# The second output of the attention block's affine goes through PSUM banks instead of an SBUF tile, with a new order of the work that prepares the weights

## The chip, the core and the metric

The kernel runs on one core of one Trainium2 chip. The core has a matrix engine (TensorE, PE), a vector engine (VectorE, DVE), an activation engine (ScalarE, ACT), GpSimd (POOL) and the queue engine SyncE (SP), which here issues only transfers. They run side by side, each through its own list of instructions in order, and wait for each other by semaphores. All but GpSimd can reach PSUM, the memory of eight banks into which TensorE writes its products. The metric is the time of one execution on the device in microseconds (us); lower is better.

## What is computed

Thirty-two independent blocks of 256 rows by 512 columns (x, and a context of the same shape) go through a grouped attention-like block and then a feed-forward block in simulated FP4. Cut to what matters:

```python
# attention block: q = layernorm(x), ctx is key and value
t = einsum('oc,bcd->bod', Wt, ctx);  p = einsum('oc,bcd->bod', Wp, q);  g = einsum('oc,bcd->bod', Wg, ctx)
att = einsum('bgcd,bgcd->bg', pg, gg) * 0.125          # one number per block and group of 32 rows
u = einsum('goc,bgcd->bgod', Wz, att * tg)
v = (u - mean(u)) / sqrt(var(u) + eps) * gamma + beta   # mean and var over each group; an affine map of each row
x = x + v + ctx
# feed-forward block, with y = layernorm(x); fp4() quantises blocks of 16 along the last axis
h = silu(fp4(y) @ fp4(w_gate).T) * (fp4(y) @ fp4(w_up).T)     # 512 -> 1408, twice
x = x + fp4(h) @ fp4(w_down).T                                # 1408 -> 512
```

## The kernel before, in words

**Tiling.** A block b has 256 rows, that is two halves s = 0, 1 of 128 partitions. A step t = 2b + s is one half of one block in the feed-forward part; there are 64 steps. Each product is of split numbers, a high and a low fp16 part, three products each (high by high, low by high, high by low).

**PSUM.** Four banks are `pairs` (two pairs: gate and up), three are `work`, one is `ubank`. `pairs` pair 0 holds the feed-forward products of the first steps; pair 1 also takes the turned weights, each set in one of its two banks. In the loop, the attention part of the next block uses `work[0]` (`gram_bank`) and `work[1]` (`mixed_bank`), and `work[2]` holds the output product. For blocks 0 and 1, which are dealt with in the opening, `gram_bank` and `mixed_bank` are the two banks of pair 0.

**The attention part of a block.** SyncE transposes the split context and q (`turn_c`, `turn_q`). TensorE multiplies them (`gram`, L511), ScalarE copies that out (`gram_copy`), TensorE applies Wg (`mixed`, L523), and VectorE sums it with Wp (`sum_pg`). TensorE makes u (`u_rows`, L538: half 0 in `ubank`, half 1 in `gram_bank`). ScalarE copies it to SBUF (`copy_u`, L828) and squares it back into the same bank for the row's variance (`u_moments`, L837). TensorE averages over groups (`group_means`, `group_spread`), GpSimd works out the coefficients in small instructions (`columns`, `columns_affine`), ScalarE applies them to u (`affine`, L847) and VectorE adds x + c (`residual`, L1244), which gives x1. There is one tile `v_sb` between `affine` and `residual`, so the affine of step t waits until residual t-1 has read it. x + c is `xc`, made by GpSimd (`add_ctx`, L1757).

**The feed-forward part of a step.** VectorE takes the statistics of x1 (`x1_moments`, `x1_mean`), GpSimd the root (`root2`), VectorE normalises (`normalise2`) and quantises: `x_first` (maxima), `x_scales`, `x_y`, `x_add`, `x_back`, `x_quant` (L1187), with a mask by ScalarE (`grain_x`); ScalarE and VectorE split it (`x_hi`, `x_lo` L1386) and SyncE transposes it (`turn_x`). TensorE makes the hidden row in three groups of columns (`hidden(j, s, c)`, L561), ScalarE and VectorE gate it (`silu_group` L952, `gated` L1395), and it is quantised in the same way (`h_first` to `h_lo`), turned (`turn_h`) and multiplied by the down weights (`output`, L572). `emit` (L1404) adds x1.

**The opening.** The three weight matrices are quantised on the chip, in twelve chunks n = 0 to 11 of 1408 columns, four for each matrix m: `weight_max` (L1191) and `weight_scales` (L1194, L1423) on VectorE, `weight_y(n)` on GpSimd (L1819), a mask by ScalarE (`weight_grain`), `weight_round(n)` on VectorE (L1448, from SBUF to `work`, then L1451, back to SBUF) and `weight_q(n)` on GpSimd (L1827). A matrix's largest scale has to be known ahead of its first weight_q: `weight_rowmax(m)` on VectorE, `top_of_rows(m)` on TensorE (L610), `weight_top(m)` on VectorE (L1431), `spread_top(m)` on TensorE (L615), `weight_unit(m)` on VectorE and `scale_all(m)` on ScalarE. Then TensorE turns the chunks in 34 sets: `turn_weights(k)` (L593), `weights_hi(k)` on ScalarE (L926), `turn_again(k)` (L601 and L603, the add-back that leaves the rest) and `weights_lo(k)` on ScalarE (L932). Set k + 2 uses the same bank as set k. Sets 0 to 10 are the gate weights, 11 to 21 the up weights (chunks 4 to 7: sets 11 and 12 need weight_q(4), 13 to 15 weight_q(5), 16 to 18 weight_q(6), 19 to 21 weight_q(7)), 22 to 33 the down weights, three to a chunk.

**What sets the order.** No scheduler runs: each engine's program is written out as calls, a long hand-laid list for the opening (blocks 0 and 1, all weights and part of block 2), then `body(i)` for i = 1 to 29 in a hardware loop, once more for i = 30, and an ending. In the opening the order on TensorE, ScalarE, VectorE and GpSimd is the whole of the matter, as a call that waits holds up what stands behind it. In the loop the attention part of block i + 1 runs beside the feed-forward part of block i. The lines at which the opening's main product starts and ends on TensorE are

```python
            pe.wait_ge(x_turned, 16)
            pe.wait_ge(pg_summed, 2)
            pe.wait_ge(rowst_ready, 2)
            pe.wait_ge(w_lo_done, sets_for_group(0))
            hidden(0, 0, 0)
...
            hidden(1, 1, 2)
            output(0)
```

## Time and profile before

| | us |
|---|---|
| median of three runs | 1752.34 (1751.98 to 1753.92) |
| profiled execution, its own time | 1750.55 |
| span of its instructions | 1748.7 |
| TensorE busy | 1682.2 (96%) |
| VectorE busy | 1518.2 (87%) |
| ScalarE busy | 825.2 (47%) |
| GpSimd busy | 705.9 (40%) |
| mean granted TensorE clock | 0.994 of 2.4 GHz |

The profile is one execution, taken by the hardware. It has the busy time of every engine, the chain of waits that ended last (followed back from the last instruction, at each step to what released it), tables by stretches of time, and the single instructions in order of time with what ended the idle time before them. A busy share of 96% is an average: most of TensorE's idle time lies in the first 100 us. Spans of GpSimd are rough; what follows it is a better measure.

### The profile page before, as it was taken

The numbers are of one execution on the slowest core, as the hardware profiler recorded it, in microseconds if no ns is written. First come the engines' busy times: TensorE is split into PE (matmuls) and PEld (weight loads), VectorE is DVE, ScalarE is ACT, GpSimd is POOL, SyncE is SP. The second block draws the span as 40 slices with busy tenths as digits, with TensorE's granted clock in tenths as the row PEclk, the third lists the DMA queues.
The fourth block names the chain that finished last, engine by engine and source line by source line (L and its number), as shares of the span: only waits on it lengthen the run. The fifth ranks groups of instructions, "written<-read, shape, count | busy, mean of one in ns | idle before, by whom it ended". The sixth has DMA issues, their size and how long they took to land.

```text
span 1748.7 us, 27776 instructions
## 1 busy us (share of the span) xinstructions
PE 1682.2 (96%) x8712; PEld 919.9 (53%) x8712; DVE 1518.2 (87%) x2569; ACT 825.2 (47%) x1470; POOL 705.9 (40%) x879
## 2 busy tenths in 40 slices
PE   2789999999999999999999999999999999999997
PEld 1666555555555555555555555555555555555543
DVE  8987888889888988898888889888988898888885
ACT  3656444544445454444454444445444444455321
POOL 6865333334444333344433334444333344443210
PEclk9999999999999999999999999999999999999998
DMA  7123344343433343344433443433443434343322
GB/s 256 34 43 73 87 92 95 87 99 88 104 71 92 88 101 91 91 97 80 94 93 89 90 99 86 105 75 88 92 101 87 98 89 94 80 93 88 64 58 51
DMA packets 415094, 156.59 MB, mean 90 GB/s; under 512 B 386144, under 2 KB 387424, under 8 KB 415072
## 3 DMA queue, kind: packets, MB, share of 16 engines
q1 hardware_dynamic: 399296, 125.89, 33.7%
q10 hardware_dynamic: 15776, 30.41, 5.4%
q8 instruction: 12, 0.20, 0.0%
q14 instruction: 10, 0.08, 0.0%
HBM read 43.03 MB, written 16.78 MB: 34 GB/s over the span
## 4 chain that ended last, share of the span: by engine, by line
PE 92%; DVE 4%; DMA 1%; ACT 1%; issue 1%; SPq 0%; POOL 0%; DVEq 0%; ACTq 0%
PE pairs L561 51%; PE work L572 25%; PE work L511 4%; PE work L523 3%; PE ubank L538 2%; PE work L538 2%; PE pairs L601 1%; DMA hT_parts<-raw 1%; PE work L583 1%; DVE w_rinv L1191 0%; DVE work L1448 0%; PE pairs L511 0%; DMA raw<-in_L_ffn_w_gate 0%; DVE x_in L1209 0%; PE pairs L593 0%
## 5 line engine op out<-in xcount | busy, mean ns | idle before, releaser
L561 PE MATMUL pairs<-w_gate_hi,xT_parts 128*128 128x512 f16 (+1 forms) x1536 | 555.8, 362 | 1.8 <-DMA xT_parts<-raw 1.4
L561 PE MATMUL pairs<-w_up_hi,xT_parts 128*128 128x512 f16 (+1 forms) x1536 | 555.1, 362 | 0.0
L572 PE MATMUL work<-w_parts,hT_parts 128*128 128x512 f16 x2079 | 458.9, 379 | 1.0 <-DMA hT_parts<-raw 1.0
L572 PEld LDWEIGHTS work<-w_parts,hT_parts 128*128 128x128 f16 x2079 | 203.3, 99 | 236.3 <-issue 1.1
L561 PE MATMUL pairs<-w_up_lo,xT_parts 128*128 128x512 f16 (+1 forms) x768 | 277.7, 362 | 0.0
L561 PE MATMUL pairs<-w_gate_lo,xT_parts 128*128 128x512 f16 (+1 forms) x768 | 277.7, 362 | 0.0
L561 PEld LDWEIGHTS pairs<-w_gate_hi,xT_parts 128*128 128x128 f16 x1536 | 152.5, 99 | 163.6 <-issue 15.2
L561 PEld LDWEIGHTS pairs<-w_up_hi,xT_parts 128*128 128x128 f16 x1536 | 150.2, 98 | 146.6
L952 ACT ACTIVATE early<-pairs,w_unit 128x512 f32<-128x512 f32 (+1 forms) x192 | 124.8, 650 | 166.9 <-PE pairs L561 166.9
L861 ACT CAST raw<-hq 128x704 f16<-128x704 f32 x126 | 98.1, 779 | 180.4 <-DVE hq L1187 179.7
L1395 DVE SCALAR_TENSOR_TENSOR h<-pairs,w_unit,early 128x512 f32<-128x512 f32 (+1 forms) x192 | 135.0, 703 | 41.8 <-ACT early L952 36.5
L903 ACT ACTIVATE wm<-h 128x1408 bf16<-128x1408 f32 (+1 forms) x64 | 86.9, 1359 | 165.1 <-DVE h L1170 165.1
L1757 POOL TENSOR_TENSOR xc<-x_in,c_in 128x512 f32<-128x512 f32 x64 | 88.8, 1388 | 176.7 <-DVE x L1244 176.7
L1806 POOL TENSOR_TENSOR ln_rs<-ln_mv,eps_col 128x1 f32<-128x1 f32 x64 | 59.2, 924 | 215.4 <-DVE ln_mv L1252 215.4
L1781 POOL TENSOR_TENSOR att<-rowst,grp 128x2 f32<-128x2 f32 x32 | 13.9, 435 | 281.3 <-DVE grp L1231 281.3
L1187 DVE SCALAR_TENSOR_TENSOR hq<-h,h_unit 128x704 f32<-128x704 f32 (+1 forms) x128 | 111.0, 888 | 5.5
L561 PEld LDWEIGHTS pairs<-w_gate_lo,xT_parts 128*128 128x128 f16 x768 | 75.0, 98 | 77.1
L561 PEld LDWEIGHTS pairs<-w_up_lo,xT_parts 128*128 128x128 f16 x768 | 75.0, 98 | 77.1
L1335 DVE TENSOR_TENSOR raw<-hq,raw 128x704 f16<-128x704 f32 x126 | 109.3, 888 | 1.5
L1191 DVE TENSOR_REDUCE h_amax<-h 128x88 f32<-128x1408 f32 (+1 forms) x65 | 103.8, 1597 | 2.2
L1170 DVE SCALAR_TENSOR_TENSOR h<-h,h_rinv 128x1408 f32<-128x1408 f32 (+1 forms) x65 | 103.9, 1599 | 0.1
L1183 DVE SCALAR_TENSOR_TENSOR h<-wm,h 128x1408 f32<-128x1408 bf16 (+1 forms) x64 | 102.4, 1602 | 1.1
(188 smaller groups left out, 2799.1 us busy)
## 6 DMA issues: line engine op xcount, KB each, us to landing
out<-raw SPq DMA_DIRECT2D x64, 256.0 KB, 2.1
c_in<-in_ctx ACTq DMA_DIRECT2D x29, 512.0 KB, 3.8
x_in<-in_x ACTq DMA_DIRECT2D x29, 512.0 KB, 5.2
raw<-in_L_ffn_w_down SPq DMA_DIRECT2D x2, 1408.0 KB, 8.7
raw<-in_L_ffn_w_gate SPq DMA_DIRECT2D x2, 1280.0 KB, 8.2
w_parts<-in_L_ffn_w_up SPq DMA_DIRECT2D x2, 1280.0 KB, 9.1
x_in<-in_x SPq DMA_DIRECT2D x3, 512.0 KB, 4.0
c_in<-in_ctx SPq DMA_DIRECT2D x3, 512.0 KB, 4.6
```

The costliest lines, as they stand in the source:

```text
L561: mm = pe.matmul(pairs[:, pair, n, 0:b - a], xT[s][part][:, k, :], w1[n][wpart][:, k, a:b], start=(k == 0 and part == 0 and wpart == 0), s ...
L572: mm = pe.matmul(obank[:, :], hT[part][:, k, :], w2[wpart][:, k, :], start=(k == 0 and part == 0 and wpart == 0), stop=(k == KH - 1 and pa ...
L861: nc.scalar.copy(hq_parts[:, 0, a:b], hq[:, a:b]).then_inc(h_hi_done, 1)
L903: nc.scalar.activation(m, y, ACT.Abs, scale=GRAIN).then_inc(done, 1)
L952: nc.scalar.activation(silu[:, (s + c) % 2, 0:b - a], pairs[:, pair_of(j, s, c), 0, 0:b - a], ACT.Silu, scale=w_unit[:, 0:1]).then_inc(sil ...
L1170: nc.vector.scalar_tensor_tensor(out=blocks(y), in0=blocks(src), scalar=SNAP_BELOW, in1=over_block(rinv), op0=ALU.mult, op1=ALU.mult).then ...
L1183: nc.vector.scalar_tensor_tensor(out=y, in0=m, scalar=GRAIN, in1=y, op0=ALU.max, op1=ALU.subtract).then_inc(done, 1)
L1187: nc.vector.scalar_tensor_tensor(out=blocks(q_out), in0=blocks(y), scalar=-factor, in1=over_block(scale), op0=ALU.mult, op1=ALU.mult).then ...
L1191: nc.vector.tensor_reduce(dst, blocks(src), AX_X, ALU.max, apply_absolute_value=True).then_inc(done, 1)
L1335: nc.vector.tensor_tensor(hq_parts[:, 1, a:b], hq[:, a:b], hq_parts[:, 0, a:b], ALU.subtract).then_inc(h_lo_done, 1)
L1395: nc.vector.scalar_tensor_tensor(out=h[:, a:b], in0=pairs[:, pair_of(j, s, c), 1, 0:b - a], scalar=w_unit[:, 1:2], in1=silu[:, (s + c) % 2 ...
L1757: nc.gpsimd.tensor_tensor(xc[:, s, :], x_in[:, s, :], c_in[:, s, :], ALU.add).then_inc(xc_ready, 1)
```

## The change

`v_sb` goes. `affine(b, s)` writes v into a bank, `v_bank(b, s)`: half 1 into `gram_bank(b)`, half 0 into `mixed_bank(b)`; both are free by then. `residual` reads it there, with `xc` from SBUF as its second input. As the two halves have a bank each, the affine doesn't wait for the residual before it any more. TensorE, which writes these banks next, now waits for the residuals: `gram(b)` for both of the block before, `mixed(b)` for the first of them, and in the opening hidden(0, 0, 0) and hidden(1, 1, 0) (in whose banks v of blocks 0 and 1 stands) for both of theirs. In the loop's body nothing changes place.

The opening's lists on TensorE, ScalarE, VectorE and GpSimd are written in a new order; the calls are the same. SyncE's isn't changed. The diff, with the lists cut:

```diff
-        v_sb = sb("v_sb", [P, D])
...
+        def v_bank(b, s):
+            return gram_bank(b) if s else mixed_bank(b)
...
             def gram(b):
-                at_least(pe, rowst_ready, HT * b)
+                at_least(pe, x1_ready, HT * b)
...
             def mixed(b):
-                at_least(pe, pg_summed, HT * b)
+                at_least(pe, x1_ready, HT * (b - 1) + 1)
...
             pe.wait_ge(pg_summed, 2)
-            pe.wait_ge(rowst_ready, 2)
+            pe.wait_ge(x1_ready, 2)
...
             pe.wait_ge(pg_summed, 4)
-            pe.wait_ge(rowst_ready, 4)
+            pe.wait_ge(x1_ready, 4)
...
             def affine(b, s):
                 act.wait_ge(aff_steps, 9 * b + 9)
-                at_least(act, x1_ready, t)
-                nc.scalar.activation(v_sb[:, :], u_sb[:, s, :], ACT.Identity, bias=att[:, 10, s:s + 1],
+                nc.scalar.activation(v_bank(b, s), u_sb[:, s, :], ACT.Identity, bias=att[:, 10, s:s + 1],
                                      scale=att[:, 8, s:s + 1]).then_inc(v_ready, 1)
...
-            def residual(t, s):
+            def residual(t, s, b):
...
-                nc.vector.tensor_tensor(x1[:, t % 4, :], v_sb[:, :], xc[:, s, :], ALU.add).then_inc(x1_ready, 1)
+                nc.vector.tensor_tensor(x1[:, t % 4, :], v_bank(b, s), xc[:, s, :], ALU.add).then_inc(x1_ready, 1)
```

What the lists say where the prediction speaks of them, beyond the rows below:

- ScalarE before: `ctx_hi(0); weight_grain(1); q_hi(0); ctx_fit_lo(0); scale_all(0)`. After: `ctx_hi(0); q_hi(0); scale_all(0); ctx_fit_lo(0)`.
- ScalarE before: `weights_hi(3); u_moments(0, 0); weights_lo(2); copy_u(0, 1); u_moments(0, 1)`, and `weights_hi(9); scale_all(1); affine(0, 1)`. After: `u_moments(0, 0); weights_lo(3); weights_hi(4); copy_u(0, 1); weights_hi(5); u_moments(0, 1)`, and `affine(0, 1); weights_hi(10); scale_all(1)`.
- GpSimd before: `weight_y(2); ctx_lo(0, 0); ctx_lo(0, 1)`. After: `weight_y(2); weight_y(3); ctx_lo(0, 0); ctx_lo(0, 1)`.
- TensorE, between gram(1) and hidden(1, 1, 0): before the turns and add-backs up to set 31, with the attention part spread among them; after `turn_weights(24); mixed(1); unit_read(2); u_rows(1, 0); turn_again(23); u_rows(1, 1); group_means(1)`, then `group_spread(1)` after set 24, and only the sets up to 27. Sets 30 to 33 stand together behind hidden(1, 1, 1).
- VectorE, at the end of the opening: before `h_units(1, 1); x1_moments(3); x1_mean(3); h_y(1); emit(0, 0, 0)`, after `x1_mean(3); emit(0, 0, 0); h_y(1); h_units(1, 1)`.
- VectorE around weight_round(4): before it stands ahead of `copy_group(0)` and `variance(0)`, after behind both.

**VectorE, the first chunk's rounding and the context's power.** The rows run from the largest of the gate weights' scales (L1427 before, L1428 after) to the context's reciprocal (`c_norm`, L1219 and L1220); L1448 and L1451 (L1449 and L1452 after) are the two halves of a weight_round, L1209 (L1210) is normalise1. Before:

```order
L1427 TENSOR_REDUCE w_max<-w_scale 128x1
L1209 TENSOR_SCALAR x_in<-x_in,ln_mv,ln_rs 128x512
L1457 TENSOR_TENSOR wuT_lo<-pairs,wuT_hi 128x512
L1431 TENSOR_REDUCE w_top<-ubank 1x1
L1191 TENSOR_REDUCE w_rinv<-w_parts 128x88
L1209 TENSOR_SCALAR x_in<-x_in,ln_mv,ln_rs 128x512
L1175 TENSOR_SCALAR w_pow<-ubank 128x1
L1437 RECIPROCAL w_pow<-w_pow 128x1
L1438 TENSOR_SCALAR w_unit<-w_pow 128x1
L1441 TENSOR_SCALAR w_gain<-w_pow 128x1
L1175 TENSOR_SCALAR c_norm<-c_norm 128x2
L1219 RECIPROCAL c_norm<-c_norm 128x2
```
and after:

```order
L1458 TENSOR_TENSOR wuT_lo<-pairs,wuT_hi 128x512
L1428 TENSOR_REDUCE w_max<-w_scale 128x1
L1192 TENSOR_REDUCE w_rinv<-w_parts 128x88
L1449 SCALAR_TENSOR_TENSOR work<-wm,raw 128x1408
L1452 SCALAR_TENSOR_TENSOR raw<-wm,work 128x1408
L1176 TENSOR_SCALAR c_norm<-c_norm 128x2
L1220 RECIPROCAL c_norm<-c_norm 128x2
L1210 TENSOR_SCALAR x_in<-x_in,ln_mv,ln_rs 128x512
```
The rounding of chunk 0 has moved ahead of the context's power, and both normalise1 behind it.

**VectorE, the end of x of step 0.** `xn<-xm,xn` are x_add and x_back (L1179 and L1183 before, L1180 and L1184 after), `xq` is x_quant, `w_top` is weight_top(2). Before:

```order
L1427 TENSOR_REDUCE w_max<-w_scale 128x1
L1252 BN_AGGR ln_mv<-ln_st 128x2
L1179 SCALAR_TENSOR_TENSOR xn<-xm,xn 128x512
L1183 SCALAR_TENSOR_TENSOR xn<-xm,xn 128x512
L1187 SCALAR_TENSOR_TENSOR xq<-xn,x_scale 128x512
L1258 TENSOR_SCALAR xn<-x,ln_mv,ln_rs 128x512
L1431 TENSOR_REDUCE w_top<-ubank 1x1
L1386 TENSOR_TENSOR raw<-xq,raw 128x512
```
and after:

```order
L1449 SCALAR_TENSOR_TENSOR work<-wm,w_parts 128x1408
L1452 SCALAR_TENSOR_TENSOR w_parts<-wm,work 128x1408
L1428 TENSOR_REDUCE w_max<-w_scale 128x1
L1180 SCALAR_TENSOR_TENSOR xn<-xm,xn 128x512
L1249 BN_STATS ln_st<-x 128x6
L1449 SCALAR_TENSOR_TENSOR work<-wm,w_parts 128x1408
L1452 SCALAR_TENSOR_TENSOR w_parts<-wm,work 128x1408
L1184 SCALAR_TENSOR_TENSOR xn<-xm,xn 128x512
L1188 SCALAR_TENSOR_TENSOR xq<-xn,x_scale 128x512
L1432 TENSOR_REDUCE w_top<-ubank 1x1
```
The rounding of chunk 7 now lies between x_add and x_back and that of chunk 6 ahead of x_add; weight_top(2) follows x_quant directly.

**TensorE, ahead of the first hidden product.** L610 and L615 (L612 and L617 after) are top_of_rows(2) and spread_top(2), `ident` with `w_parts` is a turn (L593, L595) or the first part of an add-back (L601, L603), `minus_ident` its last. Before:

```order
L615 MATMUL ubank<-w_top,ones_row 128x1
L593 MATMUL pairs<-ident,w_parts 128x128 x8
L601 MATMUL pairs<-ident,w_parts 128x128 x4
L603 MATMUL pairs<-w_up_hi,minus_ident 128x512
L601 MATMUL pairs<-ident,w_parts 128x128 x4
L603 MATMUL pairs<-w_up_hi,minus_ident 128x512
L561 MATMUL pairs<-w_gate_hi,xT_parts 128x512
```
and after:

```order
L617 MATMUL ubank<-w_top,ones_row 128x1
L595 MATMUL pairs<-ident,w_parts 128x128 x4
L603 MATMUL pairs<-ident,w_parts 128x128 x4
L605 MATMUL pairs<-w_up_hi,minus_ident 128x512
L603 MATMUL pairs<-ident,w_parts 128x128 x4
L605 MATMUL pairs<-w_up_hi,minus_ident 128x512
L595 MATMUL pairs<-ident,w_parts 128x128 x8
L603 MATMUL pairs<-ident,w_parts 128x128 x4
L605 MATMUL pairs<-w_up_hi,minus_ident 128x512
L563 MATMUL pairs<-w_gate_hi,xT_parts 128x512
```
After spread_top(2) come now the turns of sets 18 to 20 and the add-backs of 17 to 19, where there were the turns of 17 and 18 and their add-backs.

## Rows read from the trace of the kernel before

**Rows 1.** Chain of waits that ended last: start us, us, what.

```profile
164.12 7.12 PE work L572 x33
...
186.21 6.85 DMA hT_parts<-raw
193.11 7.30 PE work L572 x33
...
243.56 7.14 PE work L572 x33
```

**Rows 2.** Table by stretches: stretch, its length, busy us of the engines.

```profile
80.00:100.00 20.00, 13.78 (x85) 11.22 (x85) 16.20 (x22) 10.07 (x18) 12.01 (x10) 0.83 0.04 9
100.00:120.00 20.00, 19.00 (x116) 12.06 (x116) 16.19 (x17) 12.67 (x19) 18.60 (x9) 1.00 0.41 85
120.00:140.00 20.00, 19.17 (x138) 16.20 (x136) 16.65 (x22) 15.19 (x32) 10.58 (x4) 1.00 0.00 1
140.00:160.00 20.00, 19.07 (x118) 12.61 (x119) 14.81 (x30) 14.37 (x26) 13.56 (x23) 1.00 0.24 56
```

**Rows 3.** VectorE and GpSimd in order of time: start us, us, instruction.

```profile
34.42 2.58 POOL L1827 TENSOR_TENSOR raw<-raw,w_scale 128x1408 f32<-128x1408 f32 x1
...
82.59 2.77 POOL L1827 TENSOR_TENSOR w_parts<-w_parts,w_scale 128x1408 f32<-128x1408 f32 x1
...
105.44 3.97 POOL L1819 TENSOR_TENSOR raw<-raw,w_rinv 128x1408 f32<-128x1408 f32 x1
...
35.02 3.48 DVE L1448 SCALAR_TENSOR_TENSOR work<-wm,raw 128x1408 f32<-128x1408 bf16 x1
...
83.00 2.91 DVE L1244 TENSOR_TENSOR x<-v_sb,xc 128x512 f32<-128x512 f32 x1
...
108.55 0.74 DVE L1395 SCALAR_TENSOR_TENSOR h<-pairs,w_unit,early 128x512 f32<-128x512 f32 x1
```

**Rows 4.** In order of time: a rounding that isn't blocked; one set on TensorE.

```profile
28.26 1.62 DVE L1448 SCALAR_TENSOR_TENSOR work<-wm,raw 128x1408 f32<-128x1408 bf16 x1
29.91 1.62 DVE L1451 SCALAR_TENSOR_TENSOR raw<-wm,work 128x1408 f32<-128x1408 bf16 x1
...
122.80 0.60 PE L593 MATMUL pairs<-ident,raw 128*128 128x128 f32 x4
...
124.35 2.78 PE L511 MATMUL pairs<-qT,cT 128*128 128x256 f16 x24
```

**Rows 5.** Single lines: residual and affine over the whole span; one square into PSUM.

```profile
L1244 DVE TENSOR_TENSOR x<-v_sb,xc x64: 678/683/2912, 68.7 to 1669.2; 128x512 f32 x58, 128x512 f32<-128x512 f32 x6
...
L847 ACT ACTIVATE v_sb<-u_sb,att x64: 798/814/819, 64.3 to 1660.3; 128x512 f32<-128x512 f32 x64
...
54.01 0.69 ACT L837 ACTIVATE ubank<-u_sb,rowst 128x512 f32<-128x512 f32 x1
```

**Rows 6.** One pass of the loop: second residual, and the next gram.

```profile
1216.42 0.68 DVE L1244 TENSOR_TENSOR x<-v_sb,xc 128x512 f32 x1
...
1228.30 2.78 PE L511 MATMUL work<-qT,cT 128*128 128x256 f16 x24
```

**Rows 7.** The first half of the opening, in order of time.

```profile
24.16 2.46 DVE L1175 TENSOR_SCALAR c_norm<-c_norm 128x2 uint32<-128x2 uint32 x1
...
33.67 2.05 SPq L409 DMA_TRANSPOSE cT<-c_parts  x1
...
40.69 4.30 PE L511 MATMUL pairs<-qT,cT 128*128 128x256 f16 x24 [1.66 <-DMA qT<-q_parts]
...
61.82 1.61 DVE L1448 SCALAR_TENSOR_TENSOR work<-wm,w_parts 128x1408 f32<-128x1408 bf16 x1
```

**Rows 8.** The end of x of step 0 on VectorE; the first hidden product.

```profile
91.49 0.69 DVE L1187 SCALAR_TENSOR_TENSOR xq<-xn,x_scale 128x512 f32<-128x512 f32 x1
...
97.28 0.69 DVE L1386 TENSOR_TENSOR raw<-xq,raw 128x512 f16<-128x512 f32 x1 [3.49 <-ACT raw L855]
...
102.05 0.38 PE L561 MATMUL pairs<-w_gate_hi,xT_parts 128*128 128x512 f16 x1
```

**Rows 9.** First pass of the loop on VectorE: the wait ahead of sum_pg.

```profile
180.89 0.43 DVE L1225 SCALAR_TENSOR_TENSOR work<-work,wp 128x256 f32<-128x256 f32 x1 [2.00 <-PE work L523]
```

More of the change, by code:

```diff
@@ L1489, in _ @@
             ln1_moments(1, 0)
+            weight_max(2, 1)
             weight_rowmax(1)
-            weight_round(4)
+            ctx_power(1)
+            weight_scales(2, 0)
             copy_group(0)
-            ctx_power(1)
-            weight_max(2, 1)
             variance(0)
             ln1_moments(1, 1)
+            weight_round(4)
             weight_top(1)
-            weight_round(5)
-            weight_scales(2, 0)
-            residual(0, 0)
+            residual(0, 0, 0)
+            ln1_means(1)
@@ L1501, in _ @@
+            weight_max(2, 2)
             weight_unit(1)
             x1_moments(0)
+            weight_max(2, 3)
             x1_mean(0)
-            weight_max(2, 2)
-            weight_round(6)
-            weight_max(2, 3)
+            weight_scales(2, 1)
             normalise2(0)
-            ln1_means(1)
-            residual(1, 1)
             x_first(0)
             x_scales(0)
-            weight_scales(2, 1)
             x_y(0)
+            weight_round(5)
+            residual(1, 1, 0)
@@ L1528, in _ @@
+            normalise1(1, 0)
+            x_first(1)
+            normalise1(1, 1)
             gated(0, 0, 0)
-            weight_round(9)
-            gated(0, 0, 1)
-            x_first(1)
             x_scales(1)
             x_y(1)
-            ln1_moments(2, 0)
+            gated(0, 0, 1)
+            weight_round(9)
+            x_add(1)
             gated(0, 0, 2)
             h_first(0)
+            ln1_moments(2, 0)
             h_scales(0, 0)
-            x_add(1)
+            h_units(0, 0)
@@ L1539, in _ @@
+            h_y(0)
+            ln1_moments(2, 1)
+            sum_pg(1, 0)
+            ln1_means(2)
             x_back(1)
+            weight_round(10)
+            sum_pg(1, 1)
             x_quant(1)
-            h_y(0)
-            weight_round(10)
-            weight_round(11)
-            sum_pg(1, 0)
-            sum_pg(1, 1)
             copy_group(1)
-            ln1_moments(2, 1)
-            ln1_means(2)
             x_lo(1)
+            variance(1)
+            residual(2, 0, 1)
+            residual(3, 1, 1)
@@ L1550, in _ @@
+            x1_moments(2)
             h_snap_add(0)
             h_snap_back(0)
-            variance(1)
-            h_units(0, 0)
+            x1_mean(2)
             h_quant(0, 0)
             h_quant(0, 1)
-            residual(2, 0)
-            x1_moments(2)
-            x1_mean(2)
+            gated(1, 1, 0)
+            ctx_power(2)
+            weight_round(11)
+            normalise2(2)
+            x_first(2)
             normalise1(2, 0)
-            residual(3, 1)
-            normalise2(2)
@@ L1836, in _ @@
             weight_y(2)
+            weight_y(3)
             ctx_lo(0, 0)
@@ L1851, in _ @@
             columns_affine(0)
-            weight_y(6)
-            weight_y(7)
+            weight_q(3)
+            weight_y(8)
             root2(0)
```

259 lines of the change are left out of this document (127 added, 132 removed).

## The prediction

> **What bounds the kernel now.** I read the chain of waits first. From 155 us on it is TensorE almost without a break: the output product of step 0 ends at 164.12 + 7.12 = 171.24 us, and from then on one pass of the loop follows the other every 50.4 us (193.11 to 243.56) [rows 1]. The one DMA in the chain, at 186.21, ends where TensorE would have come anyway (0.18 us of idle time). So the time is 171.24 us of opening, call its end E, plus a loop and tail in which TensorE is the bound. Then the table by stretches: at 80 to 100 us TensorE is busy 13.8 of 20 us at a granted clock of 0.83, at 140 to 160 us it is busy 19.1 [rows 2]. What can be won or lost lies before 102 us, where the first `hidden` starts [rows 8]; call that moment T0. Behind it E follows at a distance of 69.2 us, nearly all work.
>
> **The edit in the loop: nothing.** The residual reads v from a bank instead of SBUF. Its row is 683 ns in the median [rows 5]; the nearest row with one PSUM input, `gated`, has 744 [rows 3]. Two a pass cost VectorE -0.0 to +0.12 us. The affine is 814 ns into SBUF, and the nearest ScalarE row into PSUM has 692 [rows 5]: 0 to 0.24 us less a pass. Neither is on the chain. The new waits: `gram` of the next block waits for both residuals. In the pass shown the second one starts at 1216.42 and the bank is asked for at 1228.30, 11 us later [rows 6]. `mixed` asks for an older one. I take 0, and keep -1 to +2 us for all 30 passes; TensorE doesn't wait for any of it. The order in the loop isn't changed.
>
> **The edit in the opening: a lock is avoided.** The residual of 83.00 us took 2.91 us instead of 0.68: GpSimd's instruction of 82.59 ends at 85.36, and only then does the residual run [rows 3]. `gated` with one input in PSUM ran its usual 0.74 us in the middle of GpSimd's row of 105.44 [rows 3]. So the two residuals of block 0 no longer lose 1.1 and 2.2 us. The Trainium skill, "SBUF — State Buffer", section "Who interferes with whom", says that a VectorE instruction with two SBUF inputs contends with a GpSimd instruction that reads SBUF and that the loser fully blocks, one with at most one SBUF input doesn't. The rows agree. What stays as it was: `weight_round`'s first half reads two tiles of SBUF and took 3.48 us from 35.02 on, until GpSimd's row of 34.42 was over [rows 3]. `x_y`, `x_add`, `x_back` and `x_quant` read two as well, so I let them wait in the same way.
>
> **The new order, walked.** Durations of the trace: a `weight_round` is 1.62 us twice on VectorE, only the first half able to block [rows 4]; a `weight_q` is 2.58 us on GpSimd [rows 3], and a `weight_y` I put at the same 2.6; one set of weights is 1.55 us of TensorE (122.80 to 124.35, a turn of 0.44 and an add-back of 1.11) [rows 4].
>
> (A) Up to gram(0). Before, `ctx_power(0)` was issued at 24.16 and sat 2.46 us behind `weight_y(2)` [rows 7]. Now `weight_round(0)` stands ahead of it. It can start when its mask is made, at about 23.0, and holds GpSimd off for 1.6 us, so `weight_y(2)` ends at 27.9 and `ctx_power(0)` at 28.0. `weight_y(3)` follows at once now, to 30.5, so the first normalise1 waits for that, the first half of `ctx_lo` ends at 32.2, and the second normalise1 waits until 33.5. ScalarE's `q_hi` (1.0), `scale_all` (0.5) and `ctx_fit_lo` (1.3) come after it: 36.8. SyncE issued the transposition of c at 33.67 and TensorE began gram(0) at 40.69 [rows 7]; now about 36.8 and 43.8. **+3.1 us.**
>
> (B) Up to weight_round(4). Between gram(0) and the last statistics, ScalarE and TensorE now carry sets 1 to 4, each a handshake of turn, copy, add-back, copy. I get the second `copy_u` at 60.3 and the statistics at 62.7. VectorE has `copy_group` and `variance` ahead of `weight_round(4)` now, which therefore starts at about 66.5 and ends at 69.8. Before, `weight_round(5)` began at 61.82 [rows 7]: one round more was done by 65.1. What is done earlier in exchange (weight_scales(2,0)) is 1.5 us. **About 6.5 us behind on VectorE.** The scale of the up weights follows: ScalarE's `scale_all(1)` now stands behind set 10, which needs weight_q(3), so it comes at 79, and weight_q(4) runs 79.2 to 81.9.
>
> (C) From 69.8 to x_quant(0) VectorE has about 22.5 us of work: rounds 5 to 7 9.7, two weight_max 3.1, weight_scales(2,1) 1.5, two residuals 1.3, the statistics of three rows 1.7, the unit and the row maximum 0.9, and of block 0's first x the normalising 0.5, maximum and scales 1.1, and y, add, back, quant at 0.69 each [rows 8] 2.7. The stalls: 1.3 for the last raw half, whose load starts when set 5 is done (about 64); `x_y` 2.3 behind weight_q(4); then the same thing three times, since each round releases a weight_q of 2.6 us that the next instruction with two SBUF inputs runs into: round 6 behind q(5) 2.0, `x_add` behind q(6) 2.2, `x_back` behind q(7) 2.6, and 0.7 behind add_ctx. Sum 22.5 + 11.1 = 33.6: x_quant(0) ends at 103.5. Before, it began at 91.49, and `x_lo(0)` at 97.28 after waiting 3.49 us for ScalarE [rows 8].
>
> (D) T0. `weight_top(2)` stands right behind x_quant(0), and TensorE has spread_top(2) in its order ahead of sets 17 and 18, set 19 and the turn of 20. So it stands still until 103.9, then does three sets (4.7 us) with about 1 us of handshakes: T0 at 109.5. ScalarE is held in the same way, by `x_hi(0)`. Before 102.05 [rows 8]: **+7.4 us.**
>
> (E) From T0 to E: 69.2 before. Set 19 and a turn are done ahead of it now: -2.0. hidden(1,1,0) now waits for both residuals of block 1. From gram(1) that is a chain of 18 us: gram and its copy 3.5, mixed 1.8, u_rows (in between the add-back of set 23), sum_pg behind VectorE's round 10, group_means, GpSimd's columns, group_spread, 2.8 for the affine columns, two affines 1.5, a residual 0.7. TensorE has about 15.6 us of work beside it: +2.4. The last four sets now stand together ahead of hidden(1,1,2), with the last copy uncovered: +0.7. Of the 1.0 + 0.8 + 0.9 us of idle time in the stretches up to 160 us [rows 2] I count 1.5 as gone, because ScalarE's and VectorE's work is less crowded: -1.5. Sum -0.4: E = 109.5 + 68.8 = 178.3, **+7.1 us.**
>
> (F) The first pass. emit(0) stands ahead of h_y(1) now. Before, h_y(1) was done when E came; now it starts only after E and the emit (0.75 us), and it and its mask come some 2 us later after E. VectorE waits 2.00 us for TensorE at 180.89 [rows 9], so it is just hidden; if that cover is short it costs up to 2 us. I take 0.
>
> **Sum.** The profiled execution's own time is 1750.55 us (span 1748.7, 1.85 around it); plus 7.1 is 1757.7. It stands 1.8 below the median of the three runs shown, 1752.34; on the median that gives 1759.4, and I say 1759.
>
> **Rivals.** (1) *Faster.* VectorE bounds 20 to 100 us. If the delays of A and B are swallowed (the race for the lock goes to VectorE where I gave it to GpSimd, as it can when both ask within 0.1 us), what stays is the gain: 3.3 us of residual, 3.49 us of waiting for ScalarE at 97.28 [rows 8] and less work behind T0, less 2.4 for the new wait: -4.4, 1748 us. For it speaks that VectorE has round 7 behind it at T0; against it, that weight_q always starts on the release of a round. (2) *The same.* Half of C's stalls fall away (two of the weight_q overlaps with rows that don't block): T0 +3 to +4, and the 1.5 us of D's handshakes lie under the turns: E +0 to +3.5, 1752 to 1756 us. (3) *Slower still.* TensorE stands still for some 6 us before spread_top(2), and the clock falls as at 80 to 100 us (0.83) [rows 2]: the three sets of D take nearly double, +3, and the turn of q for gram(1), which comes a little after its earliest moment, waits for GpSimd too: +1 to +3, 1763 to 1766 us. It decides only if the idle stretch ends less than four sets before T0. (4) *The edit isn't what it says*: the residual from the bank still blocks. Then 3 us more in the opening, 1762 us.
>
> **How the numbers follow.** A measurement here can tell 0.2%, 3.5 us, from no change. My forecast (E +3.5 to +9.5) 0.42, rival 3 0.09, rival 4 0.04: slower 0.55. Rival 2 0.25: the same. Rival 1 0.20: faster. The range reaches down to most of rival 1 and up over rival 3: 1748 to 1766. The likeliest case's own range is 1755 to 1762.
>
> **What would show it.** In the changed profile: gram(0) at 43 to 45 us (A); weight_round(4) starting at 65 to 68 (B); x_quant(0) ending at 102 to 105 with weight_q rows overlapping blocked VectorE rows (C); the first `hidden` at 108 to 111 with the small product of spread_top(2) a few us ahead of it (D); hidden(1,1,0) with an idle stretch of 1 to 2 us before it that a residual ends (E); output(1) 21.8 to 22 us after E (F); residual rows of 0.68 to 0.75 us in the opening, none longer; a pass of 50.3 us. T0 at or below 103 would make the prediction wrong at A to C; a pass that is not 50.3 us would make it wrong in the loop.

## The result, and the profile after

| | before | after |
|---|---|---|
| median | 1751.93 us (1750.60 to 1753.92, 10 runs) | 1755.64 us (1752.99 to 1756.57, 10 runs) |
| profiled execution, own time / span | 1750.55 / 1748.7 | 1756.30 / 1754.5 |
| TensorE busy | 1682.2 | 1686.4 |
| first `hidden` starts (T0) | 102.05 | 102.17 |
| `output(0)` ends (E) | 171.24 | 177.44 |

The ratio is 1.0019, 95% interval 1.0011 to 1.0027: slower by 3.7 us at the median, just about the 0.2% that I called the limit. Forecast were +7 and 1759. The sign was right, and 1755.64 lies in the range; the size, and the places, were not.

Chain of waits of the kernel after (start us, us, what), against [rows 1]:

```profile
102.33 5.18 PE pairs L563 x24
...
132.25 0.70 ACT u_sb L830 x2
133.28 0.82 ACT pairs L839 x2
...
142.16 1.39 ACT pairs L848 x2
144.01 0.94 PE pairs L603 x6
145.11 5.19 PE pairs L563 x24
...
170.31 7.14 PE work L574 x33
```

Table by stretches of after, against [rows 2]:

```profile
80.00:100.00 20.00, 17.46 (x130) 14.28 (x129) 19.39 (x20) 15.81 (x27) 18.23 (x11) 1.00 0.01 3
100.00:120.00 20.00, 19.32 (x113) 11.42 (x111) 17.27 (x13) 11.23 (x17) 18.18 (x10) 1.00 0.34 64
120.00:140.00 20.00, 16.46 (x97) 14.08 (x95) 14.59 (x28) 9.99 (x23) 8.28 (x14) 0.85 0.20 58
140.00:160.00 20.00, 18.26 (x105) 11.21 (x103) 15.81 (x17) 14.66 (x25) 10.23 (x9) 0.98 0.03 10
```

At 80 to 100 us TensorE has 17.46 us of work at full clock, where before it had 13.78 at 0.83. At 120 to 140 us it is the other way round: 16.46 at 0.85 against 19.17 at 1.00. So nothing is lost up to T0 and all of it between T0 and E, most of it at 120 to 145 us. TensorE there, in order of time (start us, us, instruction, idle time ahead of it and who ended it):

```profile
134.48 0.56 PE L548 MATMUL ubank<-rowst,gmean 128*128 128x6 f32 x2 [2.27 <-ACT rowst L842]
134.95 1.09 PE L595 MATMUL pairs<-ident,raw 128*128 128x128 f32 x4
135.83 1.49 PE L603 MATMUL pairs<-ident,raw 128*128 128x128 f32 x6
...
137.72 2.05 PE L603 MATMUL pairs<-ident,raw 128*128 128x128 f32 x8
...
142.31 0.52 PE L595 MATMUL pairs<-ident,raw 128*128 128x128 f32 x3 [1.25 <-ACT w_parts L933]
142.67 1.06 PE L603 MATMUL pairs<-ident,raw 128*128 128x128 f32 x8
```

`group_means(1)` waits 2.27 us for the statistics of u. What follows runs at half speed: the same eight products of an add-back take 2.05 us at 137.72 and 1.06 at 142.67. From T0 to E TensorE is busy 68.64 us and idle 6.64; before it was busy 66.43 (with set 19 and a turn more in it) and idle 2.76.

The opening in after, VectorE, against [rows 8] and the residual of [rows 3]:

```profile
78.89 0.69 DVE L1171 SCALAR_TENSOR_TENSOR xn<-xn,x_rinv 128x512 f32<-128x512 f32 x1
79.50 1.63 DVE L1449 SCALAR_TENSOR_TENSOR work<-wm,w_parts 128x1408 f32<-128x1408 bf16 x1
81.16 1.62 DVE L1452 SCALAR_TENSOR_TENSOR w_parts<-wm,work 128x1408 f32<-128x1408 bf16 x1
82.70 0.68 DVE L1245 TENSOR_TENSOR x<-pairs,xc 128x512 f32<-128x512 f32 x1
83.30 2.25 DVE L1449 SCALAR_TENSOR_TENSOR work<-wm,w_parts 128x1408 f32<-128x1408 bf16 x1
...
87.55 0.99 DVE L1180 SCALAR_TENSOR_TENSOR xn<-xm,xn 128x512 f32<-128x512 bf16 x1
...
89.07 3.41 DVE L1449 SCALAR_TENSOR_TENSOR work<-wm,w_parts 128x1408 f32<-128x1408 bf16 x1
...
94.77 0.69 DVE L1188 SCALAR_TENSOR_TENSOR xq<-xn,x_scale 128x512 f32<-128x512 f32 x1
```

and GpSimd's row beside it, three weight_q in one:

```profile
81.47 9.52 POOL L1828 TENSOR_TENSOR w_parts<-w_parts,w_scale 128x1408 f32<-128x1408 f32 x3 [4.89 <-ACT w_scale L940]
```

The residual at 82.70 runs its 0.68 us in the middle of GpSimd's row. The blocked time (what the rows take above their unblocked 1.62 or 0.68 us) is 0.63 (2.25 for 1.62) + 0.31 + 1.79 = 2.7 us, and x_quant(0) ends at 95.5.

The edit over the whole span, against [rows 5]:

```profile
L1245 DVE TENSOR_TENSOR x<-work,xc x60: 676/681/684, 205.8 to 1675.6; 128x512 f32 x58, 128x512 f32<-128x512 f32 x2
...
L1245 DVE TENSOR_TENSOR x<-pairs,xc x4: 669/686/692, 70.3 to 143.6; 128x512 f32<-128x512 f32 x4
```

### The profile page after: what moved, and what is told of

Same layout as the page of the kernel before. It is cut to its first block, busy times and chain, and to the rows that moved or that the text cites. A ratio compares the mean times of both kernels' runs of the same rounds, so it can differ in the third digit from the quotient of the medians.

```text
span 1754.5 us, 27713 instructions
## 1 busy us (share of the span) xinstructions
PE 1686.4 (96%) x8712; PEld 921.7 (53%) x8712; DVE 1521.6 (87%) x2569; ACT 824.1 (47%) x1470; POOL 702.8 (40%) x879
## 4 chain that ended last, share of the span: by engine, by line
PE 92%; DVE 3%; ACT 2%; DMA 1%; issue 1%; POOL 1%; SPq 1%; DVEq 0%; ACTq 0%; POOLq 0%
PE pairs L563 51%; PE work L574 25%; PE work L513 4%; PE work L525 3%; PE ubank L540 2%; PE work L540 2%; PE pairs L603 1%; DMA hT_parts<-raw 1%; DMA early<-in_L_xattn_Wz 1%; PE work L585 0%; PE pairs L595 0%; PE pairs L513 0%; DVE work L1449 0%; PE pairs L605 0%; POOL w_parts L1828 0%
## 5 line engine op out<-in xcount | busy, mean ns | idle before, releaser
L1184 DVE SCALAR_TENSOR_TENSOR h<-wm,h 128x1408 f32<-128x1408 bf16 (+1 forms) x64 | 102.4, 1601 | 1.1
```

What stands on the lines that cost most here:

```text
L1184: nc.vector.scalar_tensor_tensor(out=y, in0=m, scalar=GRAIN, in1=y, op0=ALU.max, op1=ALU.subtract).then_inc(done, 1)
```

## The experiments

All times are medians with the ratio to the kernel before and its 95% interval. T0, E and the busy and idle time of TensorE between them are read from one profiled execution each; from one execution to another E alone moves by 2 us and more (e7 and e9, alike up to there, have 170.67 and 168.76), so the medians decide and the profile says where. "First half" is all of the four engines' lists up to gram(1), "second half" what is behind it.

| run | first half, second half | v of block 0 / of block 1 | median | ratio | T0 | T0 to E | busy + idle | clock |
|---|---|---|---|---|---|---|---|---|
| before | old, old | SBUF / SBUF | 1751.9 | 1 | 102.1 | 69.2 | 66.4 + 2.8 | 1.00 |
| after | new, new | bank / bank | 1755.64 | 1.0019 | 102.2 | 75.3 | 68.6 + 6.6 | 0.95 |
| e1 | old, old | bank / bank | 1758.02 | 1.0041 [1.0027, 1.0055] | 99.0 | 79.6 | 69.5 + 10.1 | 0.94 |
| e2 | new, new | SBUF / SBUF | 1765.77 | 1.0080 [1.0066, 1.0094] | 109.3 | 76.7 | 68.7 + 8.0 | 0.96 |
| e3 | new, old | bank / bank | 1757.45 | 1.0031 [1.0019, 1.0044] | 102.1 | 75.5 | 66.4 + 9.1 | 0.95 |
| e4 | old, new | bank / bank | 1756.30 | 1.0027 [1.0017, 1.0037] | 98.0 | 78.1 | 69.6 + 8.5 | 0.98 |
| e5 | new, new, with filler | bank / bank | 1755.52 | 1.0022 [1.0012, 1.0033] | 101.9 | 71.7 | 67.6 (2.1 of it filler) + 4.1 | 1.00 |
| e6 | new, new, one add-back moved | bank / bank | 1755.85 | 1.0023 [1.0014, 1.0033] | 102.4 | 73.3 | 67.2 + 6.0 | 0.98 |
| e7 | old, old | bank / SBUF, the loop SBUF too | 1749.45 | 0.9989 [0.9980, 0.9998] | 97.9 | 72.8 | 68.3 + 4.5 | 0.98 |
| e8 | new, new | bank, step 1 SBUF / bank | 1760.00 | 1.0053 [1.0039, 1.0067] | 107.8 | 71.8 | 65.7 + 6.1 | 1.00 |
| e9 | old, old | bank / SBUF | 1749.47 | 0.9989 [0.9980, 0.9998] | 99.1 | 69.7 | 66.4 + 3.2 | 1.00 |
| e10 | new, old | bank / SBUF | 1748.23 | 0.9982 [0.9973, 0.9991] | 100.7 | 67.4 | 64.6 + 2.8 | 1.00 |
| e11 | new, new | bank / SBUF | 1756.49 | 1.0030 [1.0019, 1.0042] | 102.3 | 74.3 | 67.3 + 7.0 | 0.98 |
| e12 | new, new, scale_all(1) earlier | bank / bank | 1762.37 | 1.0060 [1.0046, 1.0073] | 107.9 | 71.7 | 65.7 + 6.1 | 1.00 |

The last column is the granted clock between T0 and E, as a share of full speed. The new first half does set 19 and a turn ahead of T0, which is 66.4 - 64.6 = 1.9 us less work behind it. With the new second half the same products take 65.7 us at full clock (e8 and e12) and not 64.6; what is busy above that is the lower clock.

### The edit alone, the order alone

e1 has the functions of the changed kernel and the old lists:

```diff
-            pe.wait_ge(rowst_ready, 4)
+            pe.wait_ge(x1_ready, 4)
             pe.wait_ge(x_turned, 32)
             hidden(1, 1, 0)
```

> The change's edit alone: v through the PSUM banks and the new waits on the residuals, with the opening's four lists in the order of before. Theory Q (the second part of the new order costs, TensorE idle and at half clock at 132 to 141 us): here the order is the old one, so the only cost is that hidden(1,1,0) now waits for residual(3,1). In the trace of before that row started at 151.93 and hidden(1,1,0) at 146.40, so TensorE would stand still about 5 us there, some of it given back because sets 32 and 33 wait less: 1755 to 1757 us. The two blocked residuals (83.00 and 68.75) become 0.7 us, worth 0 to -2 us at the first hidden. Rival W (the edit is free, the order is what costs): 1750 to 1752 us. Rival L (the loop itself changed): a pass differs from 50.3 us.

e2 is the reverse: the new lists with `v_sb` and the old waits.

```diff
-                nc.vector.tensor_tensor(x1[:, t % 4, :], v_bank(b, s), xc[:, s, :], ALU.add).then_inc(x1_ready, 1)
+                nc.vector.tensor_tensor(x1[:, t % 4, :], v_sb[:, :], xc[:, s, :], ALU.add).then_inc(x1_ready, 1)
```

> The new order alone: v_sb, its waits and the old waits of hidden, gram and mixed, with the new lists. Theory Q: the order costs what the change costs, since the trace of after shows hidden(1,1,0) starting on the last add-back and not on a residual: 1754 to 1757 us. Rival W2 (the new waits cost, the order is good): 1749 to 1752 us. The residual of step 1 should be blocked for up to 2 us again, which costs 0 to 1 us.

Either part alone is worse than both together: 0.41%, 0.80% and 0.19% slower than before. In e1 T0 comes 3.0 us earlier, the gain of the free residual, and then TensorE stands still ahead of hidden(1,1,0), for 6.89 us where I had expected 5. The profile names no releaser, but VectorE's second residual of block 1 ends at 150.64, just ahead of the start, and e9, without this wait, has no such stretch. TensorE then starts at half speed (0.58 instead of 0.38):

```profile
150.75 0.58 PE L563 MATMUL pairs<-w_gate_hi,xT_parts 128*128 128x512 f16 x1 [6.89 <-issue]
```

e2 was my largest miss. On VectorE:

```profile
82.05 1.42 DVE L1244 TENSOR_TENSOR x<-v_sb,xc 128x512 f32<-128x512 f32 x1
83.39 4.02 DVE L1448 SCALAR_TENSOR_TENSOR work<-wm,w_parts 128x1408 f32<-128x1408 bf16 x1
...
89.41 2.93 DVE L1179 SCALAR_TENSOR_TENSOR xn<-xm,xn 128x512 f32<-128x512 bf16 x1
...
97.25 2.96 DVE L1187 SCALAR_TENSOR_TENSOR xq<-xn,x_scale 128x512 f32<-128x512 f32 x1
```

The residual itself loses 0.74 us, what comes after it 7.4 (2.40 + 2.25 + 0.48 + 2.27). TensorE waits 4.80 us for weight_top(2) and T0 is 109.31: the very picture and moment that I had forecast for the changed kernel.

### Halves of the order

e3 takes the old lists behind gram(1), e4 the old ones ahead of it; all of v in banks. The edit of e3, with the calls drawn together in a line each:

```diff
 gram(1)
-turn_weights(24); mixed(1); unit_read(2); u_rows(1, 0); turn_again(23); u_rows(1, 1); group_means(1)
+turn_again(23); turn_weights(24); mixed(1); turn_weights(25); turn_again(24); unit_read(2); u_rows(1, 0)
```

> The change with the new order up to gram(1) and the old order from gram(1) on (the mask of chunk 10 just ahead of gram_copy(1), x_add(1) where the new order has it). Theory Q: the first part of the new order is no worse (first hidden at 102.3 in both traces, with two turns and an add-back more done), the second part costs; but the old second part has hidden(1,1,0) ahead of where x1 of block 1 is ready and stands still for it: 1752 to 1756 us, less than the edit alone by 1 to 2 us. My prediction's theory P (the first part costs, by locks): as slow as the change or slower, 1756 to 1759 us.

> The change with the old order up to gram(1) and the new order from there. Theory Q: it has all of the cost of the second part and lacks the 2 us of sets done early: 1756 to 1759 us. Theory P (first part costs): 1750 to 1753 us.

With the edit, both second halves cost 75 to 80 us. In the old one the wait is long (6.26 us idle ahead of hidden(1,1,0) in e3), in the new one it is short but the order itself is dear. e4 came out in theory Q's range, e3 above it and in that of theory P, though not for P's reason, as its T0 is that of after. This alone doesn't say whether the wait or the order is to blame; e9 to e11 do.

### Block 1 through SBUF: the wait taken away

What the banks give at T0 is block 0's residual; what they take is the wait for block 1's. So in e7 only block 0's v goes through the banks, in e9 block 0's and the loop's, and hidden(1,1,0) waits for `rowst_ready` as before. Both have the old order. The new function of e9, and its wait against that of e1:

```diff
+        def v_in_sbuf(b, s):
+            return isinstance(b, int) and b == 1
...
         def v_bank(b, s):
+            if v_in_sbuf(b, s):
+                return v_sb[:, :]
...
-            pe.wait_ge(x1_ready, 4)
+            pe.wait_ge(rowst_ready, 4)
             pe.wait_ge(x_turned, 32)
             hidden(1, 1, 0)
```

> The old order, v of block 0 through the banks, v of block 1 and of the loop through v_sb as before, with the old waits for them (gram(1) and hidden(0,0,0) wait for the two residuals of block 0). Theory W (the loss of the edit in the old order lies all in the wait of hidden(1,1,0) for block 1's residuals, the gain all in block 0): T0 at 99.0 as with the edit alone, then 69.2 to 70.2 us to E as before: E at 168.2 to 169.2, 1748.5 to 1750 us, faster than both kernels. Rival V (behind T0 VectorE is the limit, and an earlier T0 is given back by 120 us): E at 170.5 to 171.3, 1751 to 1752 us.

> As the run with block 0 alone through the banks, but the loop (blocks 2 to 31) through the banks too; only block 1 goes through v_sb. Theory W: the opening as there, E at 168.2 to 169.2. The loop edit by itself is the difference between the two runs: I expect 0 (-1 to +1 us) for 30 passes, as predicted.

e7 gave 1749.45 us (0.9989 [0.9980, 0.9998]), e9 1749.47: both faster than before, by some 2 us, and equal to each other. So the edit in the 30 passes is worth nothing that these runs can tell, and the loss of e1 was the wait of hidden(1,1,0): without it T0 to E is 69.7 us instead of 79.6, in e9. There E is 2.5 us early, of the 2.9 by which T0 is. e7's profile gave back far more: T0 97.87, 4.2 us early, but E 170.67, 0.6 early, which is rival V's range and not theory W's. At 106 us TensorE waits 2.24 us for ScalarE's copy there (1.12 in e9), and products at the lower clock follow (0.98 from T0 to E, 1.00 in e9). Its median is W's all the same.

The same with the new first half (e10) and with both new halves (e11):

> The new order up to gram(1) (exclusive), the old one from there on; only block 1's v through v_sb, so hidden(1,1,0) doesn't wait for its residuals. Against the run with the same two halves and all of v in the banks (E at 177.5, 1757.5 us) only the new wait of hidden(1,1,0) is gone. Theory W (that wait costs the 5 to 7 us, by an idle stretch of TensorE that a residual ends and the lower clock behind it): T0 at 102.2, no idle stretch over 1 us ahead of hidden(1,1,0), T0 to E 68 to 70 us, E at 170 to 172, 1750.5 to 1752.5 us. Rival O (the old second part isn't fit for the new first one, wait or no wait): E at 174 or later, 1755 us or more.

> The changed kernel, new order throughout, with one thing undone: block 1's v goes through v_sb, and hidden(1,1,0) doesn't wait for its residuals. Theory N (the new second half costs its 5 to 6 us by its order: block 1's attention in one piece, with the idle stretch ahead of group_means(1) and fewer sets done by hidden(1,1,0); the wait for the residuals is served by then): T0 at 102.2, T0 to E 74.5 to 76, 1755 to 1756.5 us, as the changed kernel. Rival W2 (the wait costs in the new order too): T0 to E at 72 or less, 1752 to 1753.5 us.

T0 to E, TensorE's columns first: e10,

```profile
100.66:168.01 67.35, 64.55 (x394) 42.88 (x393) 55.65 (x79) 43.09 (x77) 41.72 (x37) 1.00 0.33 66
```

e11,

```profile
102.32:176.62 74.30, 67.30 (x394) 44.13 (x393) 54.69 (x72) 43.03 (x77) 40.61 (x37) 0.98 0.31 60
```

and after:

```profile
102.17:177.45 75.28, 68.64 (x394) 45.42 (x393) 58.40 (x74) 43.03 (x77) 42.15 (x38) 0.95 0.30 59
```

With the same first half the four combinations are: old second half without the wait 67.4 us, with it 75.5 (e3); new second half without it 74.3, with it 75.3. The medians, in the same order: 1748.2, 1757.5, 1756.5, 1755.6. So in the old second half the wait costs 8 us (6.3 idle, 1.9 at the lower clock), 9 by the medians. In the new one no cost can be told: the idle time is 7.0 us without it and 6.6 with it, the difference of 1 us is the clock, and the medians lie the other way round. The new second half without the wait costs 7 us, 8 by the medians. Not all of the 7 is its order at work: e8 and e12 have after's second half, wait included, at full clock,

```profile
107.75:179.50 71.75, 65.67 (x394) 42.75 (x393) 51.64 (x72) 43.00 (x77) 38.32 (x36) 1.00 0.32 62
```

which is 4.4 us above e10 (3.3 idle, 1.1 busy). The rest, up to 3.5 us in after's profile, is there in some executions only. By the medians the order that serves the wait is nearly as dear as the wait. e10 is the best version: 3.5 us faster than before, 7.4 than after, and better than theory W's own range by 2.3. Its gram(1) waits 0.69 us for VectorE's `gated`, so more at T0 would not be worth its full size.

### TensorE's idle stretch and its clock

e5 puts nine products that nobody reads into the idle stretch ahead of group_means(1); e6 moves the add-back of set 24 there.

```diff
             u_rows(1, 1)
+            pe.wait_ge(rowst_ready, 3)
+            for _ in range(9):
+                pe.matmul(ubank[:, :], minus_ident[:, :], w1[0][0][:, 0, 0:512], start=True, stop=True)
             group_means(1)
```

> The changed kernel with nine idle products (128x512, fp16, into ubank, whose content nobody reads before group_means overwrites it) on TensorE right ahead of group_means(1), behind the wait for the rows' third statistic: they lie in the 2.27 us idle stretch. Theory C (the lower clock of 134.5 to 141 us, after the idle stretch, costs 2 to 3 us of the 75.1 us from T0 to E): the turn and add-back behind it run at 1.05 us instead of 2.05, E comes 2 to 3 us earlier, 1752.5 to 1754 us. Theory D (the chain of block 1's attention is the limit, TensorE's clock only fills what would be idle): the idle time ahead of hidden(1,1,0) grows by what is won, 1755 to 1756.5 us.

> The changed kernel with the add-back of set 24 (1.1 us of TensorE's own work) ahead of group_means(1) instead of behind the turn of 25, so that it lies in the 2.27 us idle stretch. Idle ahead of group_means(1) 1.2 us or less. If that keeps the clock at 1.00 in 134 to 141 us, hidden(1,1,0) starts some 2 to 3 us earlier, E 174.5 to 175.5 in the profile; by what the run with idle products gave (E 3.8 us earlier, the median 0.1), the median comes to 1754.5 to 1755.7 us, as two thirds of such a gain were given back behind E, where VectorE isn't earlier.

e5, TensorE in order of time:

```profile
130.96 2.12 PE L726 MATMUL ubank<-w_gate_hi,minus_ident 128*128 128x512 f16 x9
133.39 0.36 PE L548 MATMUL ubank<-rowst,gmean 128*128 128x6 f32 x2 [0.31 <-ACT rowst L845]
...
135.50 1.14 PE L603 MATMUL pairs<-ident,raw 128*128 128x128 f32 x8
...
141.19 0.38 PE L563 MATMUL pairs<-w_gate_hi,xT_parts 128*128 128x512 f16 x1
```

The add-back takes 1.14 us instead of 2.05. From group_means(1) to hidden(1,1,0) it is 7.8 us (133.39 to 141.19) instead of 10.5 (134.48 to 144.94). That looks as if the idle stretch had brought the lower clock and the nine products had kept it away. Other profiles speak against it. e8 has no filler and the same 2.27 us of idle time, and yet its add-back takes 1.14 us too:

```profile
139.21 0.36 PE L554 MATMUL ubank<-rowst,gmean 128*128 128x6 f32 x2 [2.27 <-ACT rowst L848]
...
141.32 1.14 PE L609 MATMUL pairs<-ident,raw 128*128 128x128 f32 x8
```

So it is in e12 (139.35, 141.46) and in e4 (135.74, 137.86). In e2 and e11 the lower clock follows the same stretch, and in e6 it follows 1.44 + 0.77 us of idle time, but for less long than in after. One profile of e5 at full clock can't show, then, that the products kept it there.

The medians agree with that: e5 has 1755.52 (1.0022 [1.0012, 1.0033]), 0.1 us from that of after and outside theory C's range, though in its own profile E is 3.8 us early (173.68; 1.1 of it was there ahead of group_means(1)). The clock differs between executions of after, too: over the whole span two of its ten have a mean of 0.996 and took 1753.0 us, the other eight have 0.993 to 0.995 and took 1755.0 to 1756.6. In e5's profile output(2) waits 1.14 us for a transfer (218.25 against 220.68 in after), and in the ending, at 1687.50, a wait for x of 2.43 us (1.51 in after) is followed by a stretch at clock 0.79. e6: 9.3 us from group_means(1) to hidden(1,1,0), E 175.68, median 1755.85 (1.0023 [1.0014, 1.0033]), no gain. Shown is that TensorE's products at 134 us run at either clock and what this costs there (2.7 us); what decides it, whether filler helps, and why e5's ending gave its gain back stay open.

### The residual in the opening, and who has the lock

e8 is the changed kernel with the v of step 1 alone in SBUF:

```diff
+        def v_in_sbuf(b, s):
+            return isinstance(b, int) and b == 0 and s == 1
```

> The changed kernel (new order, banks) with one thing undone: v of step 1 goes through v_sb. So one VectorE instruction of 0.68 us, at about 82 us, reads two SBUF tiles again. Theory T (VectorE and GpSimd take the lock in turns; while three weight_q stand in a row, one more VectorE instruction that needs it costs a whole weight_q, 2.6 us, and shifts the later ones too): x_quant(0) ends at 99 to 100.5 instead of 95.5, TensorE stands still over 4 us before spread_top(2), T0 at 108 to 109.5, 1761 to 1766 us, as with the order alone. Rival S (the cost of a blocked residual is its own wait, 0.7 to 2.2 us): T0 at 103 to 104.5, 1756 to 1758 us.

1760.0 us (1.0053 [1.0039, 1.0067]), T0 at 107.75, x_quant(0) ended at 99.6. VectorE:

```profile
81.46 1.41 DVE L1251 TENSOR_TENSOR x<-v_sb,xc 128x512 f32<-128x512 f32 x1
82.80 4.01 DVE L1455 SCALAR_TENSOR_TENSOR work<-wm,w_parts 128x1408 f32<-128x1408 bf16 x1
...
96.66 2.96 DVE L1194 SCALAR_TENSOR_TENSOR xq<-xn,x_scale 128x512 f32<-128x512 f32 x1
```

One instruction of 0.68 us that needs the second SBUF input is worth 5.6 us at T0. At E it is 2.1 us in these two profiles, as e8's has no stretch at the lower clock behind T0 and that of after has; the medians differ by 4.4, and e8's lies 1 us below theory T's range (TensorE waited 3.66 us ahead of spread_top(2), not over 4). The mechanism of theory T held: after weight_q(4) the residual takes its turn, then weight_q(5) takes its own, and round 6 waits for the whole of it (2.4 us), where in after it waited 0.63. In e8 weight_q(4) starts at 79.06, 2.4 us earlier than in after, but that isn't the cause: in e5, e6, e10 and e11, with the residual from the bank, it starts at 79.33 to 79.63, round 6 waits 0.1 us, and T0 is 100.7 to 102.4.

e12 tests the same without the residual: `scale_all(1)` four calls earlier on ScalarE, into an idle stretch, so that GpSimd starts weight_q(4) at 75.87 instead of 81.47.

```diff
             weights_lo(7)
+            scale_all(1)
             weights_lo(8)
...
             weights_hi(10)
-            scale_all(1)
```

> The changed kernel with one call moved on ScalarE: scale_all(1) five calls earlier, where ScalarE stands idle from 76.2 to 78.3 us. GpSimd idles 4.89 us before weight_q(4) (81.47), so weight_q(4) can start at 76.7. Theory G (in the changed kernel GpSimd is one chunk behind: each weight_q starts when the first half of the next weight_round gives the lock back and lies under the second half, which doesn't need it; that is why the stalls are 2.7 us and not 11.1. With weight_q(4) early, each weight_q starts only when its own round is complete, and the next first half runs into it, as I had forecast for the change): GpSimd is earlier by 4.8 us at weight_q(4), and yet round 6's and x_add's or round 7's rows are blocked for 2 us and more, x_quant(0) ends at 98.5 to 100.5 instead of 95.5, T0 at 105 to 107.5, 1758 to 1761 us. Rival E (an earlier weight_q is simply earlier, and VectorE loses at most what it loses now): x_quant(0) ends at 95.9 or before, T0 at 102.5 or before, 1754 to 1756 us.

1762.37 us (1.0060 [1.0046, 1.0073]): 6.7 us slower than after, by starting a waiting engine earlier. (The profiled execution is the fastest of the five, 1759.31, 3.0 above that of after.) GpSimd,

```profile
75.87 2.72 POOL L1828 TENSOR_TENSOR w_parts<-w_parts,w_scale 128x1408 f32<-128x1408 f32 x1 [0.68 <-ACT w_scale L940]
83.09 2.59 POOL L1828 TENSOR_TENSOR w_parts<-w_parts,w_scale 128x1408 f32<-128x1408 f32 x1 [4.49 <-DVE w_parts L1452]
88.96 2.59 POOL L1828 TENSOR_TENSOR w_parts<-w_parts,w_scale 128x1408 f32<-128x1408 f32 x1 [3.29 <-DVE w_parts L1452]
```

and VectorE beside it:

```profile
76.90 1.73 DVE L1195 TENSOR_SCALAR x_scale<-x_amax 128x32 f32<-128x32 f32 x1
...
83.46 3.70 DVE L1449 SCALAR_TENSOR_TENSOR work<-wm,w_parts 128x1408 f32<-128x1408 bf16 x1
...
89.16 2.94 DVE L1180 SCALAR_TENSOR_TENSOR xn<-xm,xn 128x512 f32<-128x512 bf16 x1
...
97.02 2.96 DVE L1188 SCALAR_TENSOR_TENSOR xq<-xn,x_scale 128x512 f32<-128x512 f32 x1
```

Each weight_q now waits for its own round (the releaser is L1452, the round's second half), starts as that ends, and the next instruction that needs the lock runs into all of it: 2.08, 2.26 and 2.27 us. With 1.55 for the `x_scale` row and 0.48 for round 7 VectorE is blocked for 8.6 us. x_quant(0) ends at 99.98, TensorE waits 4.50 us ahead of spread_top(2) and T0 is 107.89, 0.4 later than the expectation's end, the lower clock being in it.

## Why the prediction was right and wrong, step by step

**The loop, 0: right.** Residual 0.681 us against 0.683, affine 0.774 against 0.814; from E to the end of the span 1577.1 us after, 1577.5 before; e7 and e9 differ by nothing.

**The lock avoided by the residual: right, and rival 4 is out.** All 64 residuals take 0.67 to 0.69 us. What this gives was undersold: 3 us at T0 in the old order (e1), 7 in the new one (e2 against after), in single profiles. Its own wait is the smaller part; the larger is that it no longer hands the lock on.

**(A) right.** ctx_power sat 1.63 us (26.02 to 27.65) behind GpSimd, gram(0) started at 42.99 (said: 43.8). **(B) right.** weight_round(4) started at 66.86 (said: 66.5).

**(C) is the step that failed.** From the end of round 4 (70.1) to the end of x_quant(0) (95.5) VectorE had 25.4 us, of which 0.2 idle and 2.7 blocked: the work of 22.5 was right, the stalls were 2.7 and not 11.1. I had let scale_all(1) come at 79 and each weight_q start on the completion of its round. It came at 80.81, with round 5's first half under way, and weight_q(4) at 81.47. From then on GpSimd was one chunk behind: the next weight_q was already released when the lock came free, started at the end of a *first* half, and lay under the second half, the residual from the bank and other rows that don't need the lock. e12 takes this lag away and has the stalls that I forecast; e8 takes the residual's freedom away and has them too. So the place of one ScalarE call decides whether VectorE is blocked for 2.7 us or for 8.6. As far as these runs go, what counts is that weight_q(4) asks behind the start of round 5's first half (79.33 to 81.47 in after, e5, e6, e10 and e11) and not ahead of it (75.87 in e12). The Trainium skill, "SBUF — State Buffer", section "Who interferes with whom", says that issue order, not the shape of an operation, decides who blocks; the rows of e12 against those of after agree: the same list of VectorE instructions is blocked for 8.6 us in one and 2.7 in the other. I had used that page for what blocks and not for this.

**(D) fell with C.** spread_top(2) ran at 96.51 without a wait, and the three sets behind it took the 5.7 us that I had put (5.6): T0 102.17 instead of 109.5.

**(E) failed the other way.** Said: 68.8 us from T0 to E; measured 75.3, and 71.7 in the runs with this second half that had the full clock (e5, e8, e12). The -2.0 for work done ahead is right (1.9), the +0.7 for the last copy too (0.57 us of idle time). The wait of hidden(1,1,0) for the residuals, +2.4, costs nothing that can be told in this order (e11). What I had at -1.5, idle time gone because ScalarE's and VectorE's work is less crowded, is the failed term: idle time rose by 3.9 (2.76 to 6.64), of which 2.27 us stand ahead of group_means(1), 0.60 ahead of mixed(1) and 1.25 ahead of a turn that waits for ScalarE's copy, as block 1's attention now stands in one piece. Busy time rose by 4.1 us (68.64 against e10's 64.55 for the same products): 1.1 comes with the order at any clock (65.67 in e8), 3.0 is the lower clock, which came in some executions and not in others. I had put clock losses only into rival 3, and only at T0.

**(F) right.** output(1) started 21.84 us after E, before 21.87. `sum_pg`, which waited 2.00 us for TensorE in [rows 9], starts at 187.09, 9.65 us after E as before, without a wait: the cover was just long enough.

**Sum and shift.** The profiled execution came to 1756.3, I had 1757.7 for it: T0 7.3 us too late and T0 to E 6.5 too short all but cancelled, which is no merit. To that I had added 1.8 us (1.3 after rounding), as the profile of before stood below its median of three; that of after stands 0.7 above its own. So 2.0 us of the miss of 3.4 are the shift, and 1.4 the profile. The change itself was forecast at 7.1 us; by the profiles it is 5.75, by the medians 3.7, as the profile of before lies 1.4 below its median of ten (1751.93) and that of after 0.7 above its own.

**The rivals.** The time fell into rival 2's, 1752 to 1756. Of its two reasons, half of C's stalls falling away was right and too modest, with T0 at +3 to +4; the second, that E is then +0 to +3.5, was wrong in this profile (+6.2). Rival 3's chain (idle before spread_top(2), lower clock, T0 late) is what e2, e8 and e12 show. Rival 1 was wrong for this change; its time, 1748, is e10's, which got there by leaving half of the change out.

## What to carry to other kernels

When one instruction's freedom from a shared lock is to be valued, look at what the other engine has queued at that moment: the instruction's own wait can be a tenth of the gain, and it depends on which engine is behind. A buffer moved to a resource that someone else needs next (here banks in which the next main product is written) should be moved only for the tiles where that one isn't waiting: taking the change for block 0 and the loop, and leaving block 1 and the order behind gram(1) as they were, turned +3.7 us into -3.5 (with block 1 alone left as it was, the new order stayed slower, 1756.5 us). And where an order is rewritten to serve a new wait, price the order without the wait too.
